# Five edits in a two-layer kernel: 71 routed blocks, a later bias wait, shared weights by columns, clears on five engines, paired one-hots

## What was changed

- 71 instead of 72 row blocks in the routed stage; the last one stands outside the loops by twos.
- POOL waits for the bias after the first two gathers, not ahead of them.
- The shared expert's first two weights are loaded, cast and subtracted in four column pieces each, and PE waits for the piece that it uses.
- The semaphores of layer 0 are cleared by five engines, a fifth each.
- In layer 1 the one-hots are placed behind projections 17, 18, 20, 21, 23, 24, 26, 27 (before: 16, 18, ..., 30), two multiplications for each go from DVE to POOL, the table is read behind the last of them, and queries are stored as soon as their parts are there, ahead of the keys.

```diff
-BLOCKS0 = 2 * NT + E
+BLOCKS0 = 2 * NT + E - 1
 ...
                 @block.sync
                 def _(sp):
-                    for s in self.memory.semaphores:
+                    for s in sems[0::5]:
                         sp.sem_clear(s)
+
+                @block.gpsimd
+                def _(pool):
+                    for s in sems[1::5]:
+                        pool.sem_clear(s)
 ...
 # shared expert
-            for (name, _), sem in zip(weights, loaded):
-                sp.dma_start(raw[name][:], w[name]).then_inc(sem, 16)
+            for i in range(IC):
+                for name, sem in (("g", loaded[0]), ("u", loaded[1])):
+                    sp.dma_start(raw[name][:, :, columns(i)], w[name][:, :, columns(i)]).then_inc(sem, 16)
+            sp.dma_start(raw["d"][:], w["d"]).then_inc(loaded[2], 16)
 ...
-            pe.wait_ge(w_low, 2)
 ...
+                    if isinstance(g, int) and g == 0:
+                        pe.wait_ge(w_low, 2 * i + 2)
 ...
-            for n, (name, parts) in enumerate(weights):
-                act.wait_ge(loaded[n], 16)
-                nc.scalar.copy(parts["high"][:], raw[name][:]).then_inc(w_high, 1)
+            for i in range(IC):
+                for name, parts, sem in (("g", wg, loaded[0]), ("u", wu, loaded[1])):
+                    act.wait_ge(sem, 16 * IC)
+                    nc.scalar.copy(parts["high"][:, :, columns(i)], raw[name][:, :, columns(i)]).then_inc(w_high, 1)
 ...
 # routed stage
-            pool.wait_ge(bias_loaded, 16)
             with pool.Fori(0, NT) as j:
                 for s in range(2):
                     gather(j * 2 + s, s, j)
+                pool.wait_ge(bias_loaded, 16)
                 nc.gpsimd.tensor_tensor(X[:, bass.ds(j, 1), :]...
 ...
 # layer 1
-PLACE_FROM = 16
+PLACE_FROM = 17
+    PLACES = [PLACE_FROM + i // 2 * 3 + i % 2 for i in range(NC // 8)]
 ...
-                for part_no, ready, count in ((0, high_ready, g * RT + RT), (1, low_ready, g * RT + RT + BANKS)):
-                    sp.wait_ge(ready, count)
-                    for dram, tile in ((q_dram, 0), (k_dram, HC)):
+                for dram, tile in ((q_dram, 0), (k_dram, HC)):
+                    for part_no, ready, count in ((0, high_ready, g * RT + tile + HC), (1, low_ready, g * RT + tile + HC + BANKS)):
+                        sp.wait_ge(ready, count)
 ...
         @block.gpsimd
         def _(pool):
+            for i in range(NC // W):
+                s, cols = i % 2, slice(i * W, (i + 1) * W)
+                pool.wait_ge(blocks_hot, i + 1)
+                nc.gpsimd.tensor_scalar(placed[s][:, :, 0, :], hot_block[s][:], const["part_no"], None, ALU.mult)
+                nc.gpsimd.tensor_tensor(placed[s][:, :, 1, :], hot_block[s][:], spread(const["tile_no1"][:, cols], 2, [P, W, NB]),
+                                        ALU.mult).then_inc(hot_ready, 1)
             pool.wait_ge(token_ready, 1)
 ...
-                if n == PLACE_FROM - 1:
+                if n == PLACE_FROM - 2:
 ...
-                if n >= PLACE_FROM and (n - PLACE_FROM) % 2 == 0 and (n - PLACE_FROM) // 2 < NC // W:
-                    place((n - PLACE_FROM) // 2)
-            nc.tensor.matmul(ps_table, const["ones"], zeros[:], start=False, stop=True).then_inc(table_done, 1)
+                if n in PLACES:
+                    place(PLACES.index(n))
+                if n == PLACES[-1]:
+                    nc.tensor.matmul(ps_table, const["ones"], zeros[:], start=False, stop=True).then_inc(table_done, 1)
 ...
-                dve.wait_ge(blocks_hot, i + 1)
-                V.tensor_scalar(placed[s][:, :, 0, :], hot_block[s][:], const["part_no"], None, ALU.mult)
-                V.tensor_tensor(placed[s][:, :, 1, :], hot_block[s][:], spread(const["tile_no1"][:, cols], 2, [P, W, NB]),
-                                ALU.mult).then_inc(hot_ready, 1)
 ...
-                if (n - LOW_FOURTH) % 2 == 1 and (n - LOW_FOURTH) // 2 < NC // W:
-                    one_hots((n - LOW_FOURTH) // 2)
-            dve.wait_ge(table_done, 1)
+                if n + 3 in PLACES:
+                    one_hots(PLACES.index(n + 3))
+                if n == PLACES[-1]:
+                    dve.wait_ge(table_done, 1)
```

More of the change, by code:

```diff
@@ L21 @@
 F1 = 1024
-BLOCKS0 = 2 * NT + E
+BLOCKS0 = 2 * NT + E - 1
+assert BLOCKS0 % 2 == 1
 G1, CAP = 2, 160
@@ L92, in __exit__, with _ @@
             with self.nc.Block() as block:
+                sems = self.memory.semaphores
                 @block.sync
                 def _(sp):
-                    for s in self.memory.semaphores:
+                    for s in sems[0::5]:
                         sp.sem_clear(s)
+                @block.gpsimd
+                def _(pool):
+                    for s in sems[1::5]:
+                        pool.sem_clear(s)
+                @block.tensor
+                def _(pe):
+                    for s in sems[2::5]:
+                        pe.sem_clear(s)
+                @block.scalar
+                def _(act):
+                    for s in sems[3::5]:
+                        act.sem_clear(s)
+                @block.vector
+                def _(dve):
+                    for s in sems[4::5]:
+                        dve.sem_clear(s)
         return super().__exit__(*error)
@@ L634, in shared_expert @@
         wg, wu, wd = cut("wg_shared", [P, HC, I0]), cut("wu_shared", [P, HC, I0]), cut("wd_shared", [P, IC, D])
-        weights = (("g", wg), ("u", wu), ("d", wd))
+        columns = lambda i: slice(i * P, (i + 1) * P)
         xs = [cut(f"x_shared{s}", [P, HC, N]) for s in range(2)]
@@ L678, in down @@
                 if isinstance(g, int) and g == 0:
-                    pe.wait_ge(w_low, 3)
+                    pe.wait_ge(w_low, 2 * IC + 1)
                 pe.wait_ge(h_low, g * IC + IC)
@@ L738, in _ @@
             high_rows(0, 0)
-            for n, (name, parts) in enumerate(weights):
-                act.wait_ge(loaded[n], 16)
-                nc.scalar.copy(parts["high"][:], raw[name][:]).then_inc(w_high, 1)
+            for i in range(IC):
+                for name, parts, sem in (("g", wg, loaded[0]), ("u", wu, loaded[1])):
+                    act.wait_ge(sem, 16 * IC)
+                    nc.scalar.copy(parts["high"][:, :, columns(i)], raw[name][:, :, columns(i)]).then_inc(w_high, 1)
+            act.wait_ge(loaded[2], 16)
+            nc.scalar.copy(wd["high"][:], raw["d"][:]).then_inc(w_high, 1)
             with act.Fori(0, GROUPS // 2 - 1) as j:
@@ L803, in _ @@
             low_rows(0, 0)
-            for n, (name, parts) in enumerate(weights):
-                dve.wait_ge(w_high, n + 1)
-                V.tensor_tensor(parts["low"][:], raw[name][:], parts["high"][:], ALU.subtract).then_inc(w_low, 1)
+            for i in range(IC):
+                for n, (name, parts) in enumerate((("g", wg), ("u", wu))):
+                    dve.wait_ge(w_high, 2 * i + n + 1)
+                    V.tensor_tensor(parts["low"][:, :, columns(i)], raw[name][:, :, columns(i)], parts["high"][:, :, columns(i)],
+                                    ALU.subtract).then_inc(w_low, 1)
+            dve.wait_ge(w_high, 2 * IC + 1)
+            V.tensor_tensor(wd["low"][:], raw["d"][:], wd["high"][:], ALU.subtract).then_inc(w_low, 1)
             software_pipelined(dve, GROUPS, gated, add)
@@ L843, in store @@
                 sp.dma_start(y_dram[bass.ts(i, P), :], yr[s][:]).then_inc(y_stored[s], 16)
-            by_twos(sp, BLOCKS0, store)
-            for s in range(2):
-                sp.wait_ge(y_stored[s], stored(BLOCKS0 // 2 - 1))
+            by_twos(sp, BLOCKS0 - 1, store)
+            store(BLOCKS0 - 1, 0, BLOCKS0 // 2)
+            sp.wait_ge(y_stored[0], stored(BLOCKS0 // 2))
+            sp.wait_ge(y_stored[1], stored(BLOCKS0 // 2 - 1))
         @block.gpsimd
@@ L862, in _ @@
                     gather(j * 2 + s, s, j)
+                pool.wait_ge(bias_loaded, 16)
                 nc.gpsimd.tensor_tensor(X[:, bass.ds(j, 1), :].rearrange("p o d -> p (o d)"), X[:, bass.ds(j, 1), :].rearrange("p o d -> p (o d)"),
                                         bo[:], ALU.add)
-            by_twos(pool, BLOCKS0 - 2 * NT, gather, first=2 * NT)
+            by_twos(pool, BLOCKS0 - 1 - 2 * NT, gather, first=2 * NT)
+            gather(BLOCKS0 - 1, 0, BLOCKS0 // 2)
         @block.tensor
@@ L917, in _ @@
                     down(i - 1, 1 - s, before)
[L918 to L922, removed]
+            turn_rows(BLOCKS0 - 1, 0, BLOCKS0 // 2)
+            turn_hidden(BLOCKS0 - 3, 0, 0)
+            up(BLOCKS0 - 2, 1, 0)
+            down(BLOCKS0 - 3, 0, 0)
+            turn_hidden(BLOCKS0 - 2, 1, 0)
+            up(BLOCKS0 - 1, 0, 0)
+            down(BLOCKS0 - 2, 1, 0)
+            turn_hidden(BLOCKS0 - 1, 0, 0)
+            down(BLOCKS0 - 1, 0, 0)
         @block.scalar
@@ L952, in _ @@
                     copy_result(i - 1, 1 - s, j)
-            silu(BLOCKS0 - 1, 1)
-            copy_result(BLOCKS0 - 2, 0, BLOCKS0 // 2 - 1)
```

(34 more changed lines are left out.)

## The program it belongs to

```python
xn = _layernorm(x)
x = x + _L0_attn_ref(xn, ...) + _L0_ffn_ref(xn, ...)   # scan; shared expert + top 2 of 8 experts
xn = _layernorm(x)
x = x + _L1_attn_ref(xn, ...) + _L1_ffn_ref(xn, ...)   # softmax attention; 8 experts, capacity 160

# the expert part of layer 0
shared = silu(x @ Wg_s.T) * (x @ Wu_s.T) @ Wd_s.T
scores, idx = top_k(sigmoid(x @ Wr.T + rb), 2)
out = shared + sum over e of cw[e] * (silu(x @ Wg[e].T) * (x @ Wu[e].T) @ Wd[e].T)

# the expert part of layer 1: two groups of 2,048 tokens, each expert takes 160 of a group
gate, idx = top_k(softmax(x @ w_router), 2)
pos = cumsum(mask_kt, axis=1) * mask_kt - 1            # place of a token in its expert's list
y = combine @ (relu(dispatch.T @ x @ wi) @ wo)
```

## The kernel as it stood

| what | us |
|---|---|
| median of 3 runs (lowest to highest) | 1832.44 (1831.56 to 1833.96) |
| profiled execution: its time / its span | 1829.11 / 1827.3 |
| PE busy | 1661.8 (91% of the span) |
| DVE busy | 1157.3 (63%) |
| ACT busy | 850.8 (47%) |
| POOL busy | 316.1 (17%) |
| mean granted clock of PE, share of full speed | 0.964 |
| PE idle before the first transposition of the routed stage | 8.41 |
| one store of 128 KB of routed results, issue to landing (median of 72) | 1.7 |

### Profiler output for the unedited kernel

One profiled execution on the slowest core, in us unless ns is written; L12 is line 12 of the kernel. 1 busy time (PEld: TensorE's weight loads), 2 busy tenths in 40 slices (PEclk: granted clock), 3 DMA queues, 4 the chain that ended last, 5 costly groups with the idle time before them and its releaser, 6 DMA issues. The chain is left out here.

```text
span 1827.3 us, 35244 instructions
## 1 busy us (share of the span) xinstructions
PE 1661.8 (91%) x11344; PEld 1012.8 (55%) x11345; DVE 1157.3 (63%) x1711; ACT 850.8 (47%) x1613; POOL 316.1 (17%) x512
## 2 busy tenths in 40 slices
PE   5897999999997999697899799999999999998988
PEld 5564666666664789443899444444444444444435
DVE  5762222222222577585656779999999999998963
ACT  3411222222222332342444067777777777776771
POOL 0002222222222343001730101111111111111100
PEclk9998999999998999798899689999999999999999
DMA  5621111111112121366653444444344444445523
GB/s 177 236 75 32 43 46 46 46 46 43 46 43 79 51 60 55 105 244 228 164 169 114 75 76 79 79 78 78 79 78 79 78 78 78 78 89 97 127 82 122
DMA packets 107181, 168.08 MB, mean 92 GB/s; under 512 B 22949, under 2 KB 70309, under 8 KB 106701
## 3 DMA queue, kind: packets, MB, share of 16 engines
q1 hardware_dynamic: 89100, 132.52, 28.2%
q0 software_dynamic: 10560, 28.85, 6.6%
q10 hardware_dynamic: 7424, 5.35, 0.9%
HBM read 119.59 MB, written 46.55 MB: 91 GB/s over the span
## 5 line engine op out<-in xcount | busy, mean ns | idle before, releaser
L1760 ACT ACTIVATE prob<-ps_attn 128x512 f32<-128x512 f32 x1024 | 555.8, 595 | 236.4 <-PE ps_attn L1686 161.5
L1790 DVE TENSOR_REDUCE top<-ps_attn 128x2 f32<-128x1024 f32 x512 | 601.1, 1218 | 67.0 <-PE ps_attn L1662 36.1
L1679 PE MATMUL ps_attn<-q_stack,k_stack 54*128 54x512 f32 (+3 forms) x1408 | 261.3, 412 | 40.9 <-ACT prob L1760 17.7
L1679 PEld LDWEIGHTS ps_attn<-q_stack,k_stack 54*128 54x128 f32 x1408 | 119.2, 186 | 307.9 <-ACT prob L1760 262.5
L1699 PE MATMUL ps_attn<-prob,v_stage 128*32 128x512 f32 x2048 | 276.3, 612 | 2.6 <-DVE o_stage L1840 2.6
L1655 PE MATMUL ps_attn<-k_stack,q_stack 52*128 52x512 f32 (+3 forms) x1408 | 218.1, 387 | 18.8 <-DVE top L1790 6.4
L966 DVE TENSOR_TENSOR hidden<-silu,ps_routed 128x512 f32<-128x512 f32 x72 | 49.5, 687 | 217.0 <-PE ps_routed L894 217.0
L1655 PEld LDWEIGHTS ps_attn<-k_stack,q_stack 52*128 52x128 f32 x1408 | 130.8, 195 | 41.9 <-DVE top L1790 22.9
L894 PE MATMUL ps_routed<-wg,rows_t 128*128 x288 | 137.5, 600 | 0.9 <-ACT rows_t L933 0.5
L903 PE MATMUL ps_routed<-wd,hidden_t 128*128 x576 | 136.2, 379 | 1.0 <-DVE hidden_t L971 1.0
L894 PE MATMUL ps_routed<-wu,rows_t 128*128 x288 | 135.8, 594 | 0.0
(11 more groups left out here) (289 smaller groups left out, 2450.1 us busy)
## 6 DMA issues: line engine op xcount, KB each, us to landing
k_stack<-k_dram SPq DMA_DIRECT2D x192, 128.0 KB
y_rows_dram<-y_rows SPq DMA_DIRECT2D x72, 128.0 KB, 1.7
xn_rows_dram<-xn_stage SPq DMA_DIRECT2D x64, 128.0 KB, 1.7
wi_raw<-in_wi SPq DMA_DIRECT2D x8, 1024.0 KB, 5.3
wo_raw<-in_wo SPq DMA_DIRECT2D x8, 1024.0 KB, 7.8
q_dram<-qk_part SPq DMA_DIRECT2D x16, 512.0 KB, 2.8
k_dram<-qk_part SPq DMA_DIRECT2D x16, 512.0 KB, 3.8
q_stack<-q_dram SPq DMA_DIRECT2D x64, 128.0 KB
```

The source lines that it names most:

```text
L1679: last = T.matmul(ps[:, banks[h], a - half * 512:b - half * 512], ks[s][tile, side, kb * P:(kb + 1) * P].bitcast(F22), qs[s][tile, a:b].bi ...
L1760: nc.scalar.activation(prob[kb % 2][:, c, :], ps[:, SCORE_BANKS[u % 3], :], ACT.Exp, scale=UNIT[c % 2]).then_inc(exp_ready, 1)
L1790: V.reduce_max(top[:, half, :, qb], ps[:, 2 * half:2 * half + 2, :], AX.X).then_inc(s1_read, 1)
```

## Forecast, written ahead of the run

Stages stand between barriers and TensorE sets the pace in those touched, so savings should reach the end undiminished. Six terms summed to -16.6 us, giving about 1816 us, 8 in 10 between 1811 and 1823.

## Timing with the edit

The edit saved 1.1% of the run time.

The changed kernel takes 1814.18 us (median of 4 runs, 1809.93 to 1817.78) against 1833.2 us before (median of 4, 1831.56 to 1835.66): a ratio of 0.9894 with a 95% interval of 0.9866 to 0.9923, so it is faster by some 19 us. The profiled execution after took 1809.93 us with a span of 1808.1 us (before 1829.11 and 1827.3).

A forecast was written before the change was run, and what follows sets the result against it.

The forecast's parts named there:

- One block less, -5.8 us: Routed stage: neighbouring blocks' weight-times-row matmuls begin 5.8 us apart, so dropping one block saves 5.8 us.
- The bias wait, -1.8 us: Routed stage's start: GpSimd's first gather waits for the bias, TensorE for that gather; moving the wait saves some 1.8 us.
- The shared expert, -0.5 us, uncertain in sign: Shared expert's start: TensorE waits 10.33 us for the first split weights; column pieces change this by -0.5 us, sign uncertain.
- Both forces named: Shared expert: smaller casts let TensorE start sooner; ScalarE still waits for all four pieces, behind eight issues instead of two.
- The clears, -3 us: Between the layers: VectorE idles 5.80 us while SyncE clears every semaphore; sharing among five engines saves 3 us.
- The first one-hots, -1.5 us: Layer 1: TensorE waits 2.42 us for the first one-hots; the new pairing gains about 1.5 us, only from this wait.
- The tail of that stage, -4 us: Layer 1, from last key store (854.96 us) to next stage's first transfer (863.55 us): shortened by 4 us.
- both its causes: Same tail: queries stored ahead of keys take half the data off it; the earlier table takes the gathers off it.
- the strongest way to end slower: Eight short-run column loads delay shared weights and GpSimd's products hold VectorE up in layer 1: over 17 us, ending at 1834.

## Review

### Why the prediction was right, and where its terms were not

The prediction was 1816 us (1811 to 1823) from a sum of -16.6 us; measured were 1814.18 us, 19 us less than before, and -15.6 us in the traces up to the start of attention. The main cause of the gain is the routed stage: 71 blocks and the later bias wait, put alone into the kernel before, took it from 1832.14 to 1822.55 us, 9.6 us, and shortened that stage from 436.9 to 427.5 us. Of that stage's gain, 6.0 us are the dropped block and 3.0 us the wait for the bias.

That the forecast came so close is in part luck. Three of the six terms of the sum were off, and their misses partly cancelled: the edited stretches gave 14.1 us where the sum had 16.6. The other 5 us of the profiles lie in stretches that no edit touched, 3.6 us in attention, 1.2 us in the capacity experts (151.2 to 153.5 us over eight profiles of the same code) and 0.3 us ahead of the routed stage.

- *One block less, -5.8 us.* Right. From the first matmul at full speed to the stage's end the traces differ by 6.04 us. The distance between two neighbouring blocks was the price of one.
- *The bias wait, -1.8 us.* Right in kind, too small: 2.96 us to the first transposition. The step that failed took the median landing of another 128 KB transfer (1.7 us) for that of the bias. POOL had in fact stood still from the bias's issue at 144.95 to 148.23 us, 3.3 us, and with the wait moved it starts 0.31 us after the issue. The bias is a load of one row spread over all partitions, not a store of a plain tile; whether that made it slower was not tried, but its landing, 2.9 us after its issue, could have been read in the same trace.
- *The shared expert, -0.5 us, uncertain in sign.* Wrong in sign: the first matmul comes 0.33 us later, and the stage is 1.92 us longer. Both forces named were there. With the loads put back whole and the casts left in columns, the first matmul came at 6.17 us after the stage's first transfer, against 7.5 to 7.7 us with all whole and 7.8 to 9.1 us with all in columns: the casts gain about 1.4 us, the loads lose more, as eight issues of 0.5 us stand in a row and the first cast waits for the seventh. What the stage lost behind its first matmul (1.6 us) varies in length (144.7 to 146.8 us over the profiles) with the time that PE spends at the lower clock, and is not shown to come from the columns.
- *The clears, -3 us.* Right: DVE's idle time between the layers went from 5.80 to 2.57 us, and was 5.83 us again when SyncE alone cleared.
- *The first one-hots, -1.5 us.* Wrong: PE waits 2.51 us instead of 2.42. The step that failed counted the projection by which the one-hots were moved back, and gave the two products the time they had on DVE (0.26 and 0.32 us). On POOL they took 0.69 and 1.57 us, and PE was released by the second. In three other profiles with these one-hots the second took 1.34 us and PE waited 2.28 to 2.29 us; there PE's clock did not fall behind the wait, and the 32 projections took 60.5 us instead of 62.1 to 62.5. So about what the term had can come in some executions, by the clock and not by the wait.
- *The tail of that stage, -4 us.* Right in size, 3.65 us, and in both its causes: with the old order of stores alone the time behind the last projection was 9.71 us, halfway between 7.85 (changed) and 11.59 (that stage wholly as before). Before the change the last gather landed 1.8 us behind the last store and set the end; after it the last store does.

What was named as the strongest way to end slower, at over 17 us, was there in kind and small: the column loads put the first matmul off by 1.6 to 2.9 us, and POOL's products held single instructions of DVE up by 0.3 us.

The measured medians differ by 19 us, the stages before attention by 15.6. The rest is in attention, which nothing edited and which took 807.6 to 817.7 us in eight profiles of the same attention code; the profile after happened to be the shortest. PE's waits for two sets of transfers there were 9.4 and 9.8 us in the profiles before and after, and 13.1 to 16.5 us in the six others. The changed kernel itself spreads over 7.9 us in four runs. So 14 us of the gain is accounted for by the edited stretches, and the last 5 us are within that spread.

### What to carry to other kernels

Between barriers, stage lengths can be added, and an edit can be priced from its own stretch; check it there too, since the whole may hide a loss of 2 us behind a spread of 8. Before a load is split into pieces, ask what waits for a piece: here the first cast waited for all pieces of its weight, the split loads put the first matmul off by 1.6 to 2.9 us, and the split casts gained their 1.4 us only where the loads stayed whole. Take the duration of a wait from that very wait, not from a transfer of equal size.

### What the runs showed of the hardware

- A product of 128x160 on POOL took 0.45 us or 1.57 us. It was slow when it began at 811.49 us, while DVE made a one-hot of 128x1024 from two tiles in SBUF (1.22 us from 811.30 us on), and ended at 813.06 us, 0.31 us after the end of the shorter one-hot that DVE made next, also from two tiles in SBUF. It was fast at 813.70 us, while DVE split projections, with one tile read from PSUM and one from SBUF. The Trainium skill's page "SBUF — State Buffer", section "Who interferes with whom", says that "A DVE instruction with two SBUF inputs contends with a GpSimd instruction that reads SBUF", and that one with at most one SBUF input does not contend outside certain modes. The two rows agree with both halves of it: 1.57 and 0.45 us.
- Which of the two began first decided it. Over the five profiles with these products, all 15 that began while a one-hot of 128x1024 was under way took 1.34 to 1.57 us, and the 25 others 0.45 to 0.46 us. Five of these 25 were under way when such a one-hot began; in three of the five the one-hot took 1.49 us instead of 1.22, as here in the kernel where SyncE clears alone:

```profile
821.86 0.45 POOL L1136 TENSOR_TENSOR hot_block_no<-hot_block,tile_no 128x160 bf16<-128x160 bf16 x1
821.91 1.49 DVE L1352 TENSOR_TENSOR hot_row<-count_up,row_in_block 128x1024 bf16<-128x1024 f32 x1
```

- Behind its wait for the first one-hots PE's clock fell in some executions and held in others. In three profiles the wait was 2.28 to 2.29 us, and the 32 projections took 60.5 us; in the five others it was 2.42 to 2.52 us, and they took 62.1 to 62.5 us. The kernel with whole loads, where four matmuls behind the wait took 1.96 us, as at full speed, and then the kernel after, with a granted clock of 0.58 between 814 and 817 us:

```profile
809.84 0.37 PE L1197 MATMUL ps_route<-hot_block_no,hot_row 128*128 128x40 bf16 x8 [2.29 <-POOL hot_block_no L1154]
810.05 1.96 PE L1189 MATMUL ps_route<-xn_t,w_qk 128*128 128x512 f32 x4
```

```profile
814.00:817.00 3.00, 3.00 (x13) 1.16 (x12) 1.74 (x4) 0.69 (x1) 1.26 (x3) 0.58 0.90 339
```

- At the start of the shared expert the granted clock stayed at 0.50 (1.2 GHz) for over 4 us after the change, and its mean over the first 12 us from the first matmul was 0.75 to 0.86 in eight profiles that run the same matmuls.
